# Layer 1's edge attention by strips of five target tiles with sources on partitions, and four row buffers in routing

**Profile.** How to read it: one execution, slowest core, us unless ns; L and a number is a source line. 1 busy time by engine, 2 the same in 40 slices (tenths; PEclk the granted TensorE clock), 3 DMA queues, 4 the chain that set the end, 5 groups by cost and what they waited for, 6 DMA issues and landing times. The chain is left out here.

```text
span 2200.0 us, 41293 instructions
## 1 busy us (share of the span) xinstructions
PE 1942.4 (88%) x11982; PEld 1629.6 (74%) x11982; DVE 1449.7 (66%) x3643; ACT 1109.7 (50%) x2190; POOL 496.7 (23%) x554
## 2 busy tenths in 40 slices
PE   5978989889877689994999999699999858999998
PEld 3556767667644579993558888588888747999997
DVE  3779999878767655553655334899999564444443
ACT  3546666656747436662544443566666212333332
POOL 1101111158504235544100000000000003544443
PEclk9999999989975589997999999899999859999999
DMA  3024343410575112227104333122210363533232
GB/s 87 0 63 128 128 141 121 139 41 1 148 193 197 36 49 70 71 65 165 29 11 123 86 87 79 52 57 57 57 57 28 111 238 108 147 76 76 48 48 34
DMA packets 90536, 189.74 MB, mean 86 GB/s; under 512 B 14117, under 2 KB 58304, under 8 KB 90442
## 3 DMA queue, kind: packets, MB, share of 16 engines
q1 hardware_dynamic: 72778, 157.19, 24.5%
q0 software_dynamic: 17664, 31.47, 6.8%
HBM read 124.10 MB, written 64.52 MB: 86 GB/s over the span
## 5 line engine op out<-in xcount | busy, mean ns | idle before, releaser
L2341 PEld LDWEIGHTS experts_ps_h<-experts_xt,experts_up 128*128 128x128 f32 x2944 | 352.9, 194 | 10.3 <-issue 3.3
L2341 PE MATMUL experts_ps_h<-experts_xt,experts_up 128*128 128x128 f32 x2944 | 354.2, 278 | 3.0 <-DVE experts_xt L2463 1.8
L2943 PE MATMUL gat_ps_o<-Y,QT 125*125 125x256 f32 x1250 | 273.9, 379 | 0.0
L2943 PEld LDWEIGHTS gat_ps_o<-Y,QT 125*125 125x125 f32 x1250 | 232.7, 188 | 33.8
L2401 ACT ACTIVATE experts_down<-down 128x1024 f32 (+1 forms) x120 | 138.8, 1157 | 176.0 <-DVE experts_out L2451 77.6
L2353 PE MATMUL experts_ps_o<-experts_down,experts_hid 128*128 128x256 f32 x960 | 227.0, 380 | 0.0
L1294 PE MATMUL adj_ps_w<-adj_one_k,adj_one_s 128*125 128x500 bf16 x1000 | 173.6, 302 | 37.6 <-DVE adj_one_k L1214 29.3
L2433 DVE COPY experts_up<-up 128x1024 f32 (+1 forms) x184 | 122.5, 695 | 107.9 <-issue 71.0
L2353 PEld LDWEIGHTS experts_ps_o<-experts_down,experts_hid 128*128 128x128 f32 x960 | 173.4, 191 | 18.8
L2300 POOL DMA_INDIRECT experts_rows<-expert_rows,slot_src x120 | 120.2, 1002 | 175.9 <-POOLq L2068 89.3
L2605 PE MATMUL mid_ps_g<-Yp,mid_wide 125*125 125x512 f32 x625 | 159.6, 405 | 0.0
(11 more groups left out here) (432 smaller groups left out, 3858.9 us busy)
## 6 DMA issues: line engine op xcount, KB each, us to landing
adjacency<-adj_tile SPq DMA_DIRECT2D x25, 683.6 KB
adjacency_t<-adj_tile_t SPq DMA_DIRECT2D x25, 683.6 KB
XN<-adjacency SPq DMA_DIRECT2D x25, 683.6 KB
XN<-adjacency_t SPq DMA_DIRECT2D x25, 683.6 KB
up<-in_L_ffn_w SPq DMA_DIRECT2D x32, 512.0 KB
QT<-adjacency_t SPq DMA_DIRECT2D x12, 683.6 KB
down<-in_L_ffn_w SPq DMA_DIRECT2D x16, 512.0 KB
adj_in<-adjacency_t SPq DMA_DIRECT2D x7, 683.6 KB
```

The lines of the kernel that those rows point to most:

```text
L2341: last = nc.tensor.matmul(ps[:, h * 128:(h + 1) * 128], w[:, k * H + h * 128:k * H + (h + 1) * 128], xt[b][:, k, :], start=(k == 0), stop= ...
L2943: last = nc.tensor.matmul(ps_o[b][0:ROWS, 0:C], prob_t[:, s * ROWS:(s + 1) * ROWS], K.Y[:, s, :], start=(s == 0), stop=(s == TILES - 1))
```

**Timings so far.**

- median of three executions: 2201.57 us
- the profiled execution: its own time / its span: 2201.73 us / 2200.0 us
- TensorE (PE) busy: 1942.4 us, 88%
- VectorE (DVE) busy: 1449.7 us, 66%
- ScalarE (ACT) busy: 1109.7 us, 50%
- GpSimd (POOL) busy: 496.7 us, 23%
- mean granted TensorE clock: 0.926 of full speed

**Reference program.**

```python
def _gat_conv(x, W, a_src, a_dst, b, src, dst, n):
    xw = x @ W
    e = leaky_relu((xw @ a_src)[src] + (xw @ a_dst)[dst], 0.2)
    m = segment_max(e, dst, num_segments=n)
    ex = exp(e - m[dst])
    s = segment_sum(ex, dst, num_segments=n)
    alpha = ex / (s[dst] + 1e-16)
    agg = segment_sum(alpha[:, None] * xw[src], dst, num_segments=n)
    return agg + b
...
x = relu(_gcn_conv(event_emb, W1, b1, src, dst, n))
x = relu(_gat_conv(x, W2, att_src, att_dst, b2, src, dst, n))
...
xn = _layernorm(x)
x = x + _L1_gnn_ref(xn, ...) + _L1_mix_ref(xn[None], ...)[0]
x = x + _L1_ffn_ref(_layernorm(x)[None], ...)[0]   # softmax gate, the best 2 of 16 experts
```

**Modification.**

`gat` now takes five target tiles at a time (a strip of 625 targets), with sources on partitions. For each of 25 source tiles it makes the 125x625 weights in the layout that TensorE takes as stationary operand. The greatest scores of the next strip are found ahead, in halves of tiles, from masks that ScalarE makes. GpSimd puts the targets' shifts on diagonals; a product with ones spreads them over all partitions; ScalarE copies these rows out of PSUM three blocks after TensorE makes them. Both branches of the leaky ReLU are compared before one exponential. A column of ones beside the features makes the sums of the weights; ScalarE copies products and sums raw out of PSUM, and the division follows there. The bias is added to the features in `middle`, which also keeps the source scores by tile and loads three count tiles instead of four. The loops of `gat` are unrolled. `route` has four row buffers instead of two, stores the normalised rows ahead of the sums, and no longer waits on its queue for each store. Core of the diff:

```diff
+STRIPS, STRIP = 5, 5
+SWIDE = STRIP * ROWS
+HALVES = ((0, 1625), (1625, NODES))
...
-        row = [m.sb(f"row{i}", (ROWS, GROUP, C)) for i in range(2)]
+        row = [m.sb(f"row{i}", (ROWS, GROUP, C)) for i in range(4)]
...
             for g in range(GROUPS):
                 tiles = slice(g * GROUP, (g + 1) * GROUP)
+                sp.wait_ge(row_ready, g + 1 + START)
+                rows_dma(sp, K.rows_dram[g * GROUP:(g + 1) * GROUP].rearrange("t p c -> p t c"), row[g % 4],
+                         saved if g else first_saved)
                 rows_dma(sp, sums[0:NODES].rearrange("(t p) c -> p t c", p=ROWS)[:, tiles, :], K.X[:, tiles, :], kept)
-                sp.wait_ge(row_ready, g + 1 + START)
-                rows_dma(sp, K.rows_dram[g * GROUP:(g + 1) * GROUP].rearrange("t p c -> p t c"), row[g % 2], saved)
                 for e in range(shares[g + 1], shares[g + 2]):
                     weights(e)
-                sp.wait_ge(saved, g * 32 + 32 + START)
-                carry(sp, tick)
+            sp.wait_ge(first_saved, 32 + START)
+            sp.wait_ge(saved, (GROUPS - 1) * 32 + START)
...
-                if g >= 2:
-                    dve.wait_ge(t_done, g - 1 + START)
-                    dve.wait_ge(saved, (g - 1) * 32 + START)
+                if g >= 4:
+                    dve.wait_ge(t_done, g - 3 + START)
+                    dve.wait_ge(first_saved, 32 + START)
                 for u in range(GROUP):
-                    last = v.tensor_scalar(row[g % 2][:, u, :], K.X[:, g * GROUP + u, :], mv[:, u, 0:1],
+                    last = v.tensor_scalar(row[g % 4][:, u, :], K.X[:, g * GROUP + u, :], mv[:, u, 0:1],
...
-                    v.tensor_scalar(K.Y[:, y, :], ps_y[0:ROWS, 0:C], 0.0, None, ALU.add)
+                    dve.wait_ge(y_bias_in, 16 + START)
+                    v.tensor_tensor(K.Y[:, y, :], ps_y[0:ROWS, 0:C], y_bias[:], ALU.add)
+                    v.tensor_tensor_reduce(out=prod[:], in0=ps_y[0:ROWS, 0:C], in1=at_src[0:ROWS, :], scale=1.0,
+                                           scalar=0.0, op0=ALU.mult, op1=ALU.add, accum_out=K.AT_SRC[:, y:y + 1])
...
 def gat(nc, K, D):
+    STEPS = STRIPS * TILES
+    HALF = len(HALVES)
+    FINDS = {0: 0, 1: 1, 2: 2, 4: 3, 5: 4, 7: 5, 8: 6, 9: 7, 11: 8, 12: 9}
+    SHIFTS_AT, ROWS_AT, COPIES_AT, RESULTS_AT, ADDS_AT = 13, 15, 18, 7, 9
+    AHEAD, RING_B, BANKS_O = 3, 7, 7
...
+            def count_tile(t):
+                if t >= 4:
+                    sp.wait_ge(masked, (t - 3) * HALF + START)
+                rows_dma(sp, cnt[t % 4], K.adj_t[t:t + 1].rearrange("t p n -> (t p) n"), arrived[t % 4])
+
+            def strip_tile(s, i):
+                if s >= 2 and i == 0:
+                    sp.wait_ge(p_ready, (s - 1) * TILES + START)
+                t = s * STRIP + i
+                rows_dma(sp, strip[s % 2][:, i, :], K.adj[t:t + 1].rearrange("t p n -> (t p) n"), strip_in[s % 2])
+
+            count_tile(3)
+            for i in range(STRIP):
+                strip_tile(0, i)
+                if i == 1:
+                    count_tile(4)
+            for i in range(STRIP):
+                count_tile(STRIP + i)
+            for s in range(1, STRIPS):
+                for i in range(STRIP):
+                    strip_tile(s, i)
+                    if s + 1 < STRIPS:
+                        count_tile((s + 1) * STRIP + i)
...
+            def diagonals(s):
+                pool.wait_ge(shifts_ready, s + 1 + START)
+                for i in range(STRIP):
+                    t = s * STRIP + i
+                    if t >= 2:
+                        pool.wait_ge(row_done, t - 1 + START)
+                    g.tensor_tensor(diag[t % 2], K.ident_f[0:ROWS, 0:ROWS].unsqueeze(1).broadcast_to([ROWS, 2, ROWS]),
+                                    shifts[:, t, :].unsqueeze(2).broadcast_to([ROWS, 2, ROWS]),
+                                    ALU.mult).then_inc(diag_ready, 1)
...
+            def find(k):
+                t, h = divmod(k, HALF)
+                lo, hi = HALVES[h]
+                dve.wait_ge(masked, k + 1 + START)
+                v.tensor_tensor_reduce(out=absent[t % 2][:, lo:hi], in0=K.SRC[:, lo:hi], in1=absent[t % 2][:, lo:hi],
+                                       scale=1.0, scalar=-3e38, op0=ALU.subtract, op1=ALU.max,
+                                       accum_out=greatest[:, h, t:t + 1]).then_inc(found, 1)
...
+            def exponents(n):
+                s, u = divmod(n, TILES)
+                if u == 0:
+                    dve.wait_ge(row_copied, (s + 1) * STRIP + START)
+                if n >= RING_B:
+                    old, of = divmod(n - RING_B, TILES)
+                    if of == TILES - 1:
+                        dve.wait_ge(o_done, (old + 1) * STRIP + START)
+                    else:
+                        dve.wait_ge(p_used, n - RING_B + 1 - old + START)
+                v.scalar_tensor_tensor(prob[n % RING_B][:].rearrange("p a d -> p (a d)"), rows[s % 2][:, 0, :],
+                                       src8[:, u:u + 1], rows[s % 2][:, 1, :], ALU.add, ALU.max).then_inc(t_ready, 1)
+
+            def weigh(n):
+                s, u = divmod(n, TILES)
+                if u == 0:
+                    dve.wait_ge(own_added, (s + 1) * STRIP + START)
+                dve.wait_ge(exped, n + 1 + START)
+                b = prob[n % RING_B]
+                v.scalar_tensor_tensor(b[:], b[:], 1.0, strip[s % 2][:, :, u * ROWS:(u + 1) * ROWS], ALU.min,
+                                       ALU.mult).then_inc(p_ready, 1)
...
+            for k in range(STRIP * HALF):
+                find(k)
+            make_shifts(0)
+            exponents(0)
+            exponents(1)
+            for n in range(STEPS):
+                s, u = divmod(n, TILES)
+                if n + 2 < STEPS:
+                    exponents(n + 2)
+                weigh(n)
+                if s >= 1:
+                    if u == 6:
+                        invert(s - 1)
+                    elif ADDS_AT <= u < ADDS_AT + STRIP:
+                        add((s - 1) * STRIP + u - ADDS_AT)
+                if s + 1 < STRIPS:
+                    if u in FINDS:
+                        find((s + 1) * STRIP * HALF + FINDS[u])
+                    if u == SHIFTS_AT:
+                        make_shifts(s + 1)
...
+            def mask(k):
+                t, h = divmod(k, HALF)
+                lo, hi = HALVES[h]
+                if t >= 3 and h == 0:
+                    act.wait_ge(arrived[t % 4], (t // 4 + t % 4 // 3) * 32 + START)
+                if t >= 2:
+                    act.wait_ge(found, k - 2 * HALF + 1 + START)
+                nc.scalar.activation(absent[t % 2][:, lo:hi], cnt[t % 4][:, lo:hi], ACT.Relu, bias=far[:],
+                                     scale=-1e30).then_inc(masked, 1)
+
+            def row_copy(t):
+                s, i = divmod(t, STRIP)
+                act.wait_ge(row_done, t + 1 + START)
+                nc.scalar.activation(rows[s % 2][:, :, i * ROWS:(i + 1) * ROWS],
+                                     ps_r[0:ROWS, t % 2 * 256:t % 2 * 256 + 250].rearrange("p (a d) -> p a d", a=2),
+                                     ACT.Copy).then_inc(row_copied, 1)
+
+            def exponential(n):
+                s, u = divmod(n, TILES)
+                act.wait_ge(t_ready, n + 1 + START)
+                b = prob[n % RING_B][:].rearrange("p a d -> p (a d)")
+                nc.scalar.activation(b, b, ACT.Exp, bias=src2[:, u:u + 1]).then_inc(exped, 1)
...
+            for k in range(STRIP * HALF + AHEAD):
+                mask(k)
+            for t in range(STRIP):
+                row_copy(t)
+            for n in range(STEPS):
+                s, u = divmod(n, TILES)
+                exponential(n)
+                if s >= 1:
+                    if u == 1:
+                        read_out((s - 1) * STRIP)
+                        read_out((s - 1) * STRIP + 1)
+                    elif u == 2:
+                        read_out((s - 1) * STRIP + 2)
+                        read_out((s - 1) * STRIP + 3)
+                    elif u == 3:
+                        read_out((s - 1) * STRIP + 4)
+                    elif RESULTS_AT <= u < RESULTS_AT + STRIP:
+                        result((s - 1) * STRIP + u - RESULTS_AT)
+                if s + 1 < STRIPS:
+                    if u in FINDS:
+                        k = (s + 1) * STRIP * HALF + FINDS[u] + AHEAD
+                        if k < TILES * HALF:
+                            mask(k)
+                    if COPIES_AT <= u < COPIES_AT + STRIP:
+                        row_copy((s + 1) * STRIP + u - COPIES_AT)
...
+            def row(t):
+                pe.wait_ge(diag_ready, t + 1 + START)
+                if t >= 1:
+                    pe.wait_ge(row_copied, t + START)
+                nc.tensor.matmul(ps_r[0:ROWS, t % 2 * 256:t % 2 * 256 + 250], K.ones[0:ROWS, 0:ROWS],
```

(137 more changed lines are left out.)

106 lines of the change are left out of this document (29 added, 77 removed).

**After the run.** The edit hardly moved the run time (-0.16%).

The kernel with the change takes 2199.03 us (median of 20) against 2202.3 us for the kernel before (20 executions on the same chip): ratio 0.9984, interval 0.9977 to 0.999. That is 3.3 us less by the medians and 3.5 by the ratio. The profiled executions have spans of 2195.4 and 2200.0 us. The forecast was 25 us less; the time lies just inside the forecast's range, whose upper end stood almost at the time before.

What follows compares the result with a forecast made beforehand. VectorE was to become the attention stage's bound: 33 + 4 x 61.4 + 57 + 5 = 341 us, 20 less; with about 5 us from routing, 2201.6 - 25 = 2176 us, range 2156 to 2200.

Steps and rivals of the forecast that it cites:

- That the stage before was bound by TensorE, and that without transposes TensorE needs about 57 us a strip: Layer 1's edge attention: products stay at 274 us, 25 small row products add about 11 us.
- The filling, put at 33 us: Attention's start: ten searches, five rows passing between engines in turn, masks awaiting the eighth and ninth loaded tile; 33 us.
- VectorE's sum, 61.4 us: Per attention strip: 625-wide passes 39 us, ten half-tile searches 18.3, five adds 2.1, small operations 2.
- the ring of seven weight buffers: Attention strips: lets a strip's fast half make up for its slow half, so each takes 61.4 us.
- The way to a slower kernel that the forecast named: Attention: 0.95 us passes make strips 70 us, filling 38, stage 380, time about 2215 us; chance of slower 0.11.
- Routing, put at 5 us: Routing: four row buffers and the earlier store remove VectorE's 6.5 us wait, worth about 5 us at the end.
- The second reduction in the middle stage: Middle stage: the added reduction falls into VectorE's idle time.
- the last strip and tail: Attention's end: no searches, so TensorE's 57 us hold, plus 5 us in the stage's sum.

Runs made afterwards that it cites:

- the kernel with the other edits: Changed kernel with first rows copied ahead of masks, sums read later, searches spread, tile 4's counts loaded earlier, AHEAD = 1: 2176.79 us, ratio 0.9876.

**Why the prediction was wrong.**

The change was forecast to make the kernel 25 us faster and made it 3.3 us faster, and all of that is routing. The attention stage is as long as before, 361.5 us against 360.8, where 340.6 was forecast. The main cause is the order in which two engines do work for the next strip: ScalarE's masks for the second strip stood ahead of the first strip's row copies, and VectorE's ten searches of a strip (for the greatest scores of the next) stood together in its first 13 of 25 steps. With the order of loads, copies, masks, reads and searches changed and no work left out, the kernel took 2176.79 us and the stage 339.1 us.

Against the kernel before, the five strips and the tail take 318.6 us where the tiles and their tail took 342.2, which saves 23.6 us; the filling takes 43.0 us to the first product instead of 18.6 to the first transpose, which takes 24.4 us back.

- **That the stage before was bound by TensorE, and that without transposes TensorE needs about 57 us a strip: right.** Before, TensorE was busy 340.6 of the 340.7 us from the first transpose to the last product. Of the changed kernel's strips the last took 55.6 us with TensorE never idle. With each search cut to 125 columns, which leaves out most of it, strips took 56.5 us.
- **The filling, put at 33 us: mis-sized, 43.0 us.** The forecast named the masks that wait for the eighth and ninth loaded tile, but showed no time of their own for them. The three masks of the next strip stand in ScalarE's order ahead of the first strip's row copies; ScalarE waited 9.54 us for the load and then made masks for 4.7 us, so that the first row, ready at 1403.3 us, was copied at 1411.8. The Trainium skill, page "TensorE: Matmul & The Clock Gate", section "Architectural detail: the array is 16× 32×32, not 1× 128×128", calls ScalarE's and VectorE's queues strictly first-in, first-out; the trace agrees, with 8.5 us between the row and its copy. With the copies ahead of the masks the first product came after 36.4 us and the stage took 6.6 us less. With the fifth tile's counts also loaded one place earlier and one mask ahead of its search instead of three, beside other edits, it came after 33.1 us, close to the 33 forecast.
- **A strip costs VectorE's sum, 61.4 us, because the ring of seven weight buffers lets its fast half make up for its slow half: the sum was right, the evening out failed.** In strips 1 and 2 VectorE was busy 60.1 us, with passes that took 0.75 us from start to start against 0.78 in the forecast; but the four strips with searches took 65.2, 64.7, 64.7 and 64.6 us, 13.5 us more in all. In the steps with searches VectorE falls behind and TensorE stands, about 6 us a strip. Afterwards VectorE cannot build a lead: it waits 4.2 us a strip for exponentials and rows, because ScalarE, in order, waits for TensorE's rows and sums. Spreading the same searches evenly brought strips 1 and 2 to 60.4 and 60.5 us and the kernel to 0.993 of the time before. Reading the sums two steps later alone brought the strips to 63.1 us, so the wait for the sums is shown by a run; that for the rows is read from the trace and was not tested alone. VectorE waited for the ring only in the last strip; with five buffers instead of seven strips took 66.2 us.
- **The way to a slower kernel that the forecast named, passes of 0.95 us each, did not come about.** The stage lost its gain without it, and the filling was longer than even the 38 us of that case.
- **Routing, put at 5 us: right.** With only the routing changed the kernel took 2195.26 us, ratio 0.9969, 6.8 us less, and VectorE's 6.5 us wait for the stores is gone.
- **The second reduction in the middle stage costs nothing: right.** From that stage's first product to the attention's first operation 227.5 us passed before and 227.7 after.

The 20.9 us by which the stage missed its forecast (361.5 against 340.6) are thus 10.0 in the filling and 13.5 in four strips, less 2.6 in the last strip and tail, which took 59.4 us where 62 was forecast. The 2176.79 us with the order mended are about what was forecast for the change itself. With GpSimd's small operations after the first strip moved to ScalarE and VectorE as well the kernel took 2169.75 us, ratio 0.985 (0.9836 to 0.9863) to the kernel before, the shortest of the kernels that leave nothing out.

**What to carry to other kernels.**

Where work is laid out by hand on engines that run in order, adding up each engine's time per strip gives a floor, not the strip: look for the instruction that stands ahead of a critical one and waits for something later (a load for the next round, another engine's last product). Spread the extra work of a round evenly over its steps; a ring of buffers helps only as far as every engine between the two is free to run ahead. When tiles are made five times larger, cost the filling by its own chain, load by load and copy by copy.

**What the runs showed of the hardware.**

VectorE's passes grow beside GpSimd's, and GpSimd's beside VectorE's. The timeline of the changed kernel has the same GpSimd product at 0.60 us while VectorE is idle and at 0.90 us beside it, and the same 625-wide pass at 1.20 us beside that product and at 0.86 us alone:

```profile
1403.34 0.60 POOL L2836 TENSOR_TENSOR XN<-ident_f,gat_shifts 125x250 f32<-125x250 f32 x1 [0.77 <-PE gat_ps_r L3009]
...
1470.64 0.90 POOL L2836 TENSOR_TENSOR XN<-ident_f,gat_shifts 125x250 f32<-125x250 f32 x1 [0.94 <-PE gat_ps_r L3009]
...
1471.00 1.20 DVE L2884 SCALAR_TENSOR_TENSOR gat_prob<-gat_rows,gat_src 125x625 f32<-125x625 f32 x1
...
1472.85 0.86 DVE L2884 SCALAR_TENSOR_TENSOR gat_prob<-gat_rows,gat_src 125x625 f32<-125x625 f32 x1
```

With GpSimd idle after the first strip the kernel with the other edits fell from ratio 0.9876 to 0.985, and its stage by 6.6 us, though VectorE had five small additions a strip more; the diagonals were also made on ScalarE into five buffers instead of two, so not all of it need be the contention. The Trainium skill, page "SBUF — State Buffer", section "🔬 SBUF: two separate sides", tells of a port pair that these two engines lock against each other for a whole instruction. The trace agrees that these two collide; the pass grew by 0.34 us and the product by 0.30, and whether each waited for the whole of the other cannot be read from these rows.

The granted clock was 0.50 in the filling, where TensorE was busy 5.9 of 43.3 us (the 1.2 GHz level), and 1.00 from strip 1 on (2.4 GHz). The two instructions of one row's product took 1.16 to 1.20 us there and 0.58 us later. In the filling each row was made after the copy of the one before, and the copies followed each other every 1.70 to 1.73 us.
